# Sums over edges redistributed over the engines, and first graph inputs with statistics one chunk ahead

**Profiler page.** One profiled execution on the slowest core, in us unless ns is written; L12 is line 12 of the kernel. 1 busy time (PEld: TensorE's weight loads), 2 busy tenths in 40 slices (PEclk: granted clock), 3 DMA queues, 4 the chain that ended last, 5 costly groups with the idle time before them and its releaser, 6 DMA issues. The chain is left out here.

```text
span 6350.9 us, 95918 instructions
## 1 busy us (share of the span) xinstructions
PE 4353.1 (69%) x21956; PEld 3597.0 (57%) x21957; DVE 3077.6 (48%) x7271; ACT 1965.1 (31%) x4234; POOL 2891.1 (46%) x3069
## 2 busy tenths in 40 slices
PE   4666662666998677766677666676667766667578
PEld 3444441555887566655566555565556655556555
DVE  3443447775222444554445544455445454445644
ACT  1111111002222344433444434343334433444311
POOL 1444441551333355544555355553555535555233
PEclk8777776996999788887888888888888888888679
DMA  4554542663655444433444343343444434434332
GB/s 148 157 152 149 161 145 83 174 165 102 183 175 150 126 114 118 118 101 105 112 117 119 92 120 112 112 118 95 117 113 113 118 94 117 113 110 120 96 105 93
DMA packets 429288, 782.90 MB, mean 123 GB/s; under 512 B 212508, under 2 KB 269456, under 8 KB 411943
## 3 DMA queue, kind: packets, MB, share of 16 engines
q0 software_dynamic: 136704, 360.53, 20.9%
q1 hardware_dynamic: 275047, 375.24, 19.1%
q10 hardware_dynamic: 17472, 46.44, 2.4%
HBM read 669.16 MB, written 114.48 MB: 123 GB/s over the span
## 5 line engine op out<-in xcount | busy, mean ns | idle before, releaser
L1907 POOL DMA_INDIRECT g_g<-xl_table,g_idx x2080 | 1970.5, 947 | 1633.6 <-issue 1096.5
L1951 PE MATMUL g_b<-g_onehot,g_msg 128*128 128x128 f32 x8320 | 1383.5, 320 | 908.8 <-ACT g_msg L2010 442.6
L1951 PEld LDWEIGHTS g_b<-g_onehot,g_msg 128*128 128x128 f32 x8320 | 1303.1, 230 | 1132.7 <-DVE agg L2039 877.2
L2039 DVE TENSOR_TENSOR agg<-agg,g_b 128x256 f32 x2080 | 867.6, 417 | 1298.9 <-DMA ex_b<-in_f_b 785.5
L1938 PE MATMUL g_b<-g_we,g_ea 128*128 128x256 f32 x4160 | 1307.0, 445 | 194.6 <-DVE g_msg L2026 127.6
L1938 PEld LDWEIGHTS g_b<-g_we,g_ea 128*128 128x128 f32 x4160 | 852.3, 227 | 316.4 <-DVE g_msg L2026 152.0
L2010 ACT ACTIVATE g_msg<-g_msg 128x512 f32<-128x512 f32 x1040 | 650.8, 626 | 1171.9 <-DVE g_msg L2026 1049.5
L2026 DVE TENSOR_TENSOR g_msg<-g_g,g_b 128x512 f32<-128x512 f32 x1040 | 710.5, 683 | 560.9 <-remote 303.2
L523 PE MATMUL sc_pe_h<-ae_h_rows,sc_onehot 128*128 x1664 | 513.1, 460 | 301.4 <-DVE sc_prod L628 251.4
L491 POOL DMA_INDIRECT sc_g<-h_table,sc_idx x416 | 396.7, 954 | 475.7 <-DVE sc_alpha L620 354.2
L523 PEld LDWEIGHTS sc_pe_h<-ae_h_rows,sc_onehot 128*128 128x128 f32 x1664 | 351.8, 222 | 417.2 <-issue 356.1
(11 more groups left out here) (306 smaller groups left out, 3549.8 us busy)
## 6 DMA issues: line engine op xcount, KB each, us to landing
g_ea<-in_ea SPq DMA_DIRECT2D x260, 512.0 KB
ex_w<-in_f_w SPq DMA_DIRECT2D x80, 1024.0 KB
e_rows<-sc_g SPq DMA_DIRECT2D x52, 1088.0 KB
g_g<-xl_table,g_idx POOLq DMA_INDIRECT x2080
at_g<-e_rows ACTq DMA_DIRECT2D x52, 544.0 KB, 4.0
at_g<-e_rows SPq DMA_DIRECT2D x52, 544.0 KB, 3.7
xl_table<-g_rows SPq DMA_DIRECT2D x25, 640.0 KB, 3.8
sc_rel<-rel_row ACTq DMA_DIRECT2D x52, 256.0 KB
```

What stands on the lines that cost most here:

```text
L1907: nc.gpsimd.indirect_dma_start(out=g.g[:, j, :], out_offset=None, in_=k.xl_table[:, :], in_offset=bass.IndirectOffsetOnAxis(ap=g.idx[:, q, ...
L1951: last = nc.tensor.matmul(ps[u % (SB // 2)][:, at:at + P], g.msg[:, j, b * P:(b + 1) * P], g.onehot[:, j, :], start=True, stop=True)
L2039: nc.vector.tensor_tensor(window, window, ps[u % (SB // 2)][:, i * D:(i + 1) * D] .rearrange("p (b n) -> p b n", b=K), ALU.add).then_inc(g ...
```

**Starting point.**

| | before |
|---|---|
| time, median of 3 | 6351.07 us (6327.09 to 12421.81) |
| the profiled execution | 6352.72 us, span 6350.9 us |
| granted TensorE clock, mean | 0.831 |
| busy over the span | PE 69%, PEld 57%, DVE 48%, ACT 31%, POOL 46% |
| the attention sums, 1077 to 1434 us | PE 227.0, DVE 262.7, POOL 190.5, ACT 0.0 us busy; clock 0.95, DMA share 0.61 |
| the first graph inputs, from 2057.7 us | in 2062 to 2135 us: PE 47.6, DVE 34.8, ACT 14.7 us busy |
| rows of a quarter, issue to landing | 3.7 us (SyncE's queue), 4.0 us (ScalarE's queue) |
| weights of half a turn, issue to landing | 4.2 us, 32 KB |

**Reference program.**

```python
attn = ex / jnp.maximum(denom[dst], 1e-10)                  # 8 heads for each edge
out = jax.ops.segment_sum(h_src * attn[..., None], dst, num_segments=n)   # attention sums
...
x = x + _L1_gnn_ref(_layernorm(x, axis=-1), ...)            # first graph inputs: layer norm
xl = h @ W[l] + b[l]                                        # and the first layer's product
```

**Modification.** The products of the attention sums all go to POOL, one tile at a time. ScalarE makes the one-hots, four tiles at a time: the distance |column - destination| for each tile, then relu(1 - distance) for the four. VectorE keeps only the adds. SyncE issues all loads: a quarter's rows again once POOL has multiplied them, and the attention weights two turns ahead into two buffers. `recycle` clears its semaphores on three engines. In the first graph inputs the first chunk of x is loaded ahead of the layer's weights and the others behind them; statistics and root run one chunk ahead of normalisation, and normalisation and bias alternate tile by tile.

```diff
--- before.py
+++ after.py
@@ -122,8 +122,18 @@
         with self.nc.Block() as block:
             @block.gpsimd
             def _(pool):
-                for s in live:
+                for s in live[0::3]:
                     pool.sem_clear(s)
+            @block.sync
+            def _(sp):
+                for s in live[1::3]:
+                    sp.sem_clear(s)
+            @block.scalar
+            def _(act):
+                for s in live[2::3]:
+                    act.sem_clear(s)
         self.sems.close()
...
@@ -823,78 +833,94 @@
...
     PAIRS, QUADS = BODY // 2, BODY // 4
-    OF_POOL = 3
+    ROUNDS = 2
     with ExitStack() as c:
...
         g = sb("g", [P, BODY, GROW])
-        attn = sb("attn", [P, BODY, HEADS])
+        attn = sb("attn", [P, ROUNDS, BODY, HEADS])
         msg = sb("msg", [P, BODY, D])
         onehot = sb("onehot", [P, BODY, P])
+        one = sb("one", [P, 1])
+        away = sb("away", [P, 2, 4, P])
         ps = [bank(f"ps{u}") for u in range(PAIRS)]
         rows_in = [sem(f"rows_in{v}") for v in range(QUADS)]
-        attn_in = [sem(f"attn_in{q}") for q in range(2)]
-        weighted, weighted_pool, hot, summed, added = map(sem, (
-            "weighted", "weighted_pool", "hot", "summed", "added"))
+        attn_in = [sem(f"attn_in{n}") for n in range(2 * ROUNDS)]
+        weighted, unit, distance, hot, summed, added = map(sem, (
+            "weighted", "unit", "distance", "hot", "summed", "added"))
         block = c.enter_context(nc.Block())
...
         def rows_of(it, v):
...
-        def load_rows(engine, v, at):
-            engine.dma_start(g[:, 4 * v:4 * v + 4, :], at).then_inc(rows_in[v], 16)
-        def weigh(engine, it, j):
-            engine.wait_ge(rows_in[j // 4], it * 16 + 16)
-            engine.wait_ge(attn_in[j // HALF], it * 16 + 16)
-            engine.wait_ge(summed, it * BODY + j // 2 * 2 + 2)
-            return (nc.vector if engine is nc.vector else nc.gpsimd).tensor_tensor(
+        def product(r, j):
+            return nc.gpsimd.tensor_tensor(
                 msg[:, j, :].rearrange("p (h c) -> p h c", h=HEADS), head_cols(g[:, j, 0:HROW]),
-                attn[:, j, :].unsqueeze(2).broadcast_to([P, HEADS, HD]), ALU.mult)
+                attn[:, r, j, :].unsqueeze(2).broadcast_to([P, HEADS, HD]), ALU.mult)
         @block.sync
         def _(sp):
-            def attn_of(q, it):
-                return tile_rows(k.attn_d, it * BODY + q * HALF, HALF)
-            def load_attn(q, at):
-                sp.dma_start(attn[:, q * HALF:(q + 1) * HALF, :], at).then_inc(attn_in[q], 16)
+            def load_rows(v, it):
+                sp.dma_start(g[:, 4 * v:4 * v + 4, :], rows_of(it, v)).then_inc(rows_in[v], 16)
+            def load_attn(r, q, it):
+                sp.dma_start(attn[:, r, q * HALF:(q + 1) * HALF, :], tile_rows(k.attn_d, it * BODY + q * HALF, HALF)
+                             ).then_inc(attn_in[2 * r + q], 16)
+            load_attn(0, 0, 0)
+            load_rows(0, 0)
+            load_rows(1, 0)
+            load_attn(0, 1, 0)
+            load_rows(2, 0)
+            load_rows(3, 0)
             for q in range(2):
-                load_attn(q, attn_of(q, 0))
-                load_rows(sp, 2 * q, rows_of(0, 2 * q))
-            with sp.Fori(0, ITERS - 1) as it:
-                nxt = sp.snap(it + 1)
-                at = [(rows_of(nxt, 2 * q), attn_of(q, nxt)) for q in range(2)]
-                used = [sp.snap(it * BODY + 4 * (v + 1) + BODY) for v in range(QUADS)]
-                for q in range(2):
-                    sp.wait_ge(summed, used[2 * q])
-                    load_rows(sp, 2 * q, at[q][0])
-                    sp.wait_ge(summed, used[2 * q + 1])
-                    load_attn(q, at[q][1])
+                load_attn(1, q, 1)
+            with sp.Fori(0, ITERS // ROUNDS - 1) as turn:
+                for r in range(ROUNDS):
+                    it = turn * ROUNDS + r
+                    for v in range(QUADS):
+                        sp.wait_ge(weighted, it * BODY + 4 * (v + 1))
+                        load_rows(v, it + 1)
+                        if v % 2 == 1:
+                            load_attn(r, v // 2, it + ROUNDS)
+            for v in range(QUADS):
+                sp.wait_ge(weighted, (ITERS - 2) * BODY + 4 * (v + 1))
+                load_rows(v, ITERS - 1)
+        @block.gpsimd
+        def _(pool):
+            with pool.Fori(0, ITERS // ROUNDS) as turn:
+                for r in range(ROUNDS):
+                    it = turn * ROUNDS + r
+                    for j in range(BODY):
+                        if j % 4 == 0:
+                            pool.wait_ge(rows_in[j // 4], it * 16 + 16)
+                        if j % HALF == 0:
+                            pool.wait_ge(attn_in[2 * r + j // HALF], turn * 16 + 16)
+                        if j % 2 == 0:
+                            pool.wait_ge(summed, it * BODY + j + 2)
+                        product(r, j).then_inc(weighted, 1)
         @block.scalar
         def _(act):
-            for q in range(2):
-                load_rows(act, 2 * q + 1, rows_of(0, 2 * q + 1))
-            with act.Fori(0, ITERS - 1) as it:
-                nxt = act.snap(it + 1)
-                at = [rows_of(nxt, 2 * q + 1) for q in range(2)]
-                used = [act.snap(it * BODY + 4 * (2 * q + 2) + BODY) for q in range(2)]
-                for q in range(2):
-                    act.wait_ge(summed, used[q])
-                    load_rows(act, 2 * q + 1, at[q])
-        @block.gpsimd
-        def _(pool):
-            with pool.Fori(0, ITERS) as it:
+            act.sem_inc(hot, 2)
+            act.wait_ge(unit, 1)
+            with act.Fori(0, ITERS) as it:
                 for v in range(QUADS):
-                    for j in range(4 * v, 4 * v + OF_POOL):
-                        weigh(pool, it, j).then_inc(weighted_pool, 1)
+                    act.wait_ge(hot, it * QUADS + v + 1)
+                    for n in range(4):
+                        nc.scalar.activation(away[:, v % 2, n, :], k.iota_row[:], ACT.Abs,
+                                             bias=k.dst_rel[:, bass.ds(it * BODY + 4 * v + n, 1)], scale=-1.0
+                                             ).then_inc(distance, 1)
+                    act.wait_ge(distance, it * BODY + 4 * v + 4)
+                    act.wait_ge(summed, it * BODY + 4 * v + 4)
+                    nc.scalar.activation(onehot[:, 4 * v:4 * v + 4, :].rearrange("p t n -> p (t n)"),
+                                         away[:, v % 2, :, :].rearrange("p t n -> p (t n)"), ACT.Relu, bias=one[:, 0:1],
+                                         scale=-1.0).then_inc(hot, 1)
         @block.tensor
         def _(pe):
@@ -903,11 +929,9 @@
             with pe.Fori(0, ITERS) as it:
...
                     v = u // 2
-                    if u % (PAIRS // 2) == 0:
-                        pe.wait_ge(hot, it * 2 + u // (PAIRS // 2) + 1)
-                    pe.wait_ge(weighted_pool, it * (OF_POOL * QUADS) + OF_POOL * v + 2 + u % 2)
-                    if u % 2 == 1:
-                        pe.wait_ge(weighted, it * QUADS + v + 1)
+                    if u % 2 == 0:
+                        pe.wait_ge(hot, it * QUADS + u // 2 + 3)
+                    pe.wait_ge(weighted, it * BODY + 2 * u + 2)
                     pe.wait_ge(added, it * BODY + 2 * u + 2)
...
@@ -920,15 +944,8 @@
         def _(dve):
...
+            nc.vector.memset(one[:], 1.0).then_inc(unit, 1)
             dve.sem_inc(added, BODY)
-            def hot_half(it, q):
-                shape = [P, HALF, P]
-                nc.vector.tensor_tensor(onehot[:, q * HALF:(q + 1) * HALF, :],
-                                        k.iota_row[:].unsqueeze(1).broadcast_to(shape),
-                                        k.dst_rel[:, bass.ds(it * BODY + q * HALF, HALF)].unsqueeze(2).broadcast_to(shape),
-                                        ALU.is_equal).then_inc(hot, 1)
             def add_tile(n, j, base):
...
@@ -938,24 +955,15 @@
...
-            def body(it, first, final):
+            def body(it, first):
                 bases = lagging_bases(k, dve, base_regs, it * BODY)
-                for u in range(PAIRS):
-                    if u % 2 == 1:
-                        weigh(dve, it, 2 * u + 1).then_inc(weighted, 1)
-                    for j in (2 * u, 2 * u + 1):
-                        if j >= LAG or not first:
-                            add_tile(it * BODY + j - LAG, (j - LAG) % BODY, bases[j])
-                    if u == 1:
-                        hot_half(it, 1)
-                    if u == PAIRS // 2 + 1 and not final:
-                        hot_half(it + 1, 0)
-            hot_half(0, 0)
-            body(0, True, False)
-            with dve.Fori(1, ITERS - 1) as it:
-                body(it, False, False)
-            body(ITERS - 1, False, True)
+                for j in range(BODY):
+                    if j >= LAG or not first:
```

(68 more changed lines are left out.)

**After the run.** New time over old: 0.9827, so faster.

The changed kernel took 6243.46 us (median of 9 runs, 6226.35 to 6263.17) against 6355.22 us (10 runs), ratio 0.9827 with 95% interval [0.9806, 0.9847]: 1.73% faster, about 110 us. The ratio leaves out the one of the ten at 12421.81 us, a slow run.

| stretch | before | after | difference |
|---|---|---|---|
| start to the sums' first load | 1078.8 | 1076.5 | -2.3 |
| attention sums | 352.8 | 296.5 | -56.3 |
| first mixture of experts | 612.9 | 612.8 | -0.1 |
| clearing of semaphores | 13.2 | 8.6 | -4.6 |
| first graph inputs, to the first gather | 65.6 | 48.1 | -17.6 |

What follows compares the result with a forecast made beforehand. The prediction took POOL to bound the changed sums at about 10.4 us a turn. Savings of 70 us in the sums, 6 in the clearing and 10 in the inputs took 6351 us to 6265 us, range 6215 to 6325.

Steps and rivals of the forecast that it cites:

- three gains: Predicted savings: 70 us in the attention sums, 6 us in the clearing of semaphores, 10 us in the first graph inputs.
- VectorE carries the turn before the change: Attention sums before: 13.15 us a turn, VectorE's adds and one-hots 9.1 us with four products on top; no engine fills it.
- POOL's waits for the attention weights cost nothing: Attention sums before: POOL idle 268.8 us, 141.9 us of it until attention weights land, while VectorE carries the turn.
- Afterwards VectorE has the adds alone, 6.7 us, and POOL sets about 10.4 us a turn: Attention sums after: POOL's 16 products at 0.644 us, 10.3 us, bound the turn; 270 us plus a few at both ends.
- ScalarE's estimate of 10 us: Attention sums after: ScalarE's distances and four further instructions, 8.7 us busy a turn, some 10 us with waits, an estimate.
- 70 us saved in the sums: Attention sums: from about 342 us to 270 us plus a few at both ends, all of the saving on the path.
- Six us from the clearing on three engines: Clearing of semaphores: POOL idle 13.24 us across it, of which three engines sharing it save 6 us.
- ten from the first graph inputs: First graph inputs: TensorE's 5.1 us wait for weights behind x and each chunk's late root, together 10 us saved.
- The inputs' term: The 10 us predicted to be saved in the first graph inputs.
- Slower, if one queue's loads come one after another: Attention sums: SyncE's loads in series make a 23.2 us turn, 603 us stage, about 6595 us in all; slower 0.04.
- The sum of 86 us: Whole kernel: savings in sums, clearing and first graph inputs together, 6351 less 86 gives 6265 us, 1.4% faster.

**Why the prediction was right in the sum and wrong in what sets the turn.**

The prediction had the kernel 86 us faster, 1.4%; it became 1.73% faster, [1.53, 1.94]. Of the three gains that it named one was too large, one too small and one about right. The main cause of the measured outcome is that VectorE, which set the turn of the sums, lost its one-hots: put back alone on VectorE, they take the sums' stage from 296.5 to 345.6 us, 49 us. One product in four put back alone takes it to 311.5 us, 15 us. The two make 64 us, more than the stage gained; the runs don't show why, and none takes the second buffer of weights or the single queue out of the changed kernel. The sums as a whole fell by 56.3 us in the profiles, and with the change to the sums alone the kernel took 0.9897 [0.9851, 0.9942] of the time before.

- *VectorE carries the turn before the change, and POOL's waits for the attention weights cost nothing.* Shown. VectorE loads the 16 window positions of a turn's adds into registers once a turn. With them loaded only once in the kernel before (the sums then land in wrong places), and nothing done for the weights, the stage fell from 352.8 to 310.7 us. What the step left out is this load, 1.10 us, and the register work around it, together 1.7 us a turn in which VectorE's row in the timeline is empty.
- *Afterwards VectorE has the adds alone, 6.7 us, and POOL sets about 10.4 us a turn.* This is the step that failed. VectorE still sets the turn, at 11.09 us: its adds last 0.42 us but follow each other at 0.59 us, 9.40 us for sixteen, and the register load with the work around it adds 1.69 us. POOL's sixteen products need 9.2 to 9.4 us, not 10.3: products of 0.62 us that run back to back start 0.58 to 0.59 us apart, and the mean of 0.644 us in the kernel before held longer ones, 0.80 us beside VectorE's one-hots and 0.67 us beside its products, against 0.61 us otherwise. ScalarE's estimate of 10 us was high as well, and it never set the turn: with the positions loaded once it still idled 0.41 us in each quarter of the 9.20 us, which leaves it 7.6 us of work. With the positions loaded once in the changed kernel the turn fell from 11.09 to 9.20 us and the stage to 247.0 us, and only then POOL set it.
- *70 us saved in the sums.* It was 56.3 us, of which the turn's 2.06 us times 26 make 53.6. VectorE's removed work, 63.9 us of one-hots and 49.8 us of products in the kernel before, was worth far less than its busy time: put back into the changed kernel a one-hot cost 0.94 us against 1.35 us busy, a product 0.14 us against 0.53 us. "Minimize op *count*, not sems", says the Trainium skill, VectorE: DVE Perf Modes, section Rules for kernel authors; the trace agrees in direction alone, as 104 products less on VectorE gained 15.0 us.
- *Six us from the clearing on three engines, ten from the first graph inputs.* Measured 4.6 and 17.6 us. The inputs' term was mis-sized: TensorE's 5.1 us wait for the layer's weights went, and from the first chunk's normalisation to the fifth's it is 21.0 us instead of 44.2 us, as the root of the next chunk no longer comes behind this chunk's copies. Against that the first chunk begins later, 11.6 us into the stage instead of 7.4 us, since the second chunk's statistics now come ahead of it and wait for their x. With these two parts alone the kernel took 0.9947 [0.992, 0.9974] of the time before.
- *Slower, if one queue's loads come one after another.* They didn't: loads of rows landed in 4.6 us instead of 3.7 to 4.0 us, and overlapped, as four of 4.6 us and two of 4.2 us went into each turn of 11.09 us; POOL waited for rows only at the stage's beginning.
- *The sum of 86 us.* In the profiles the three terms make 78.5 us, near 86 because an error of 13.7 us in the sums and one of 7.6 us in the inputs offset each other, which is luck. The medians differ by about 110 us. Most of the 30 us between the two is a difference between executions of the changed kernel: its profiled one took 6270.56 us, 27.1 us above the median of its runs and slower than any of them, while that of the kernel before (6352.72 us) lay within 3 us of its median. Where in the program these 27 us lie, and whether they come with the change, no run shows. The graph layers and the second mixture, whose code is the same in all kernels here, took 4145 to 4201 us in six profiled executions on one chip, so one pair of profiles can't settle 30 us there. No experiment was made on it.

**What to carry to other kernels.**

To find what sets a loop, look for the gap that recurs once a turn on every engine and for the engine on which it comes first; register loads leave no row in the timeline and have to be asked for by their tile, and the releaser shown is only whoever acted last. Cost an engine's line by the time from one instruction's start to the next, not by durations, and what a removed instruction brings by the distance between its neighbours with and without it. When the engine that carries the turn is relieved, ask what is left in its line, sequencer work included, before another engine is named as the next limit.

**What the runs showed of the hardware.**

Loading 16 window positions into VectorE's registers took 1.10 us, four of them 0.35 us, and with the branch and register work around it the load holds VectorE's line 1.69 us a turn. Taking it out, with 12 address instructions a turn, was worth 49.5 us in the changed kernel and 42.1 us in the one before, not much less than the 56.3 us of the change to the sums. Dependent adds of 0.42 us follow each other at 0.59 us, and an independent product of 0.42 us between two pairs lengthens the line by 0.05 to 0.09 us where it isn't slowed. Part of the gap between the adds is register work: with the positions fixed, the second add of a pair starts 0.46 us after the first without an address instruction between them and 0.55 us with one, and it waits for the first in both cases.

POOL's products took 0.62 us in the mean (0.65 at most) beside VectorE's adds from PSUM, but 0.72 us with the one-hots back on VectorE: 1.06 us, up to 1.61 us, for those that ran beside a one-hot and 0.61 us for the others. VectorE's one-hots then took 1.35 us instead of 1.23 us. This is in line with the Trainium skill, GPSIMD Engine Reference, section Key points, by which POOL contends with VectorE's instructions that have two SBUF inputs; the one-hots are such, and the adds, with one operand in PSUM, are not.
